# Sine-cosine attention in strips, with angles on values and results, and a lagged memory filter

**Trace summary.** How to read it: one execution, slowest core, us unless ns; L and a number is a source line. 1 busy time by engine, 2 the same in 40 slices (tenths; PEclk the granted TensorE clock), 3 DMA queues, 4 the chain that set the end, 5 groups by cost and what they waited for, 6 DMA issues and landing times. The chain is left out here.

```text
span 2774.5 us, 44124 instructions
## 1 busy us (share of the span) xinstructions
PE 2399.1 (86%) x17708; PEld 1786.6 (64%) x17708; DVE 1440.9 (52%) x1881; ACT 1043.2 (38%) x1823; POOL 452.1 (16%) x318
## 2 busy tenths in 40 slices
PE   5899989788888888997998759999789898699994
PEld 3566666566777565334436549999567666499993
DVE  3455538486675585215987742222477677411114
ACT  2666646333332344442006511111256555233331
POOL 1233210011000100002001012222144310222221
PEclk7999999798787799997999969999799999699996
DMA  6999920031000001000000056666300000545542
GB/s 212 324 332 333 321 77 1 5 115 55 0 1 0 18 1 47 1 0 9 0 0 12 1 198 221 222 219 222 129 2 2 1 16 1 209 162 178 189 157 97
DMA packets 200287, 283.72 MB, mean 102 GB/s; under 512 B 17016, under 2 KB 180360, under 8 KB 187416
## 3 DMA queue, kind: packets, MB, share of 16 engines
q1 hardware_dynamic: 192608, 260.54, 28.7%
q0 software_dynamic: 7488, 20.46, 2.2%
HBM read 209.72 MB, written 71.24 MB: 101 GB/s over the span
## 5 line engine op out<-in xcount | busy, mean ns | idle before, releaser
L2634 PE MATMUL psum<-L_ffn_tile_in,L_ffn_first 128*128 128x128 f32 x2964 | 347.4, 277 | 0.0
L2634 PEld LDWEIGHTS psum<-L_ffn_tile_in,L_ffn_first 128*128 128x128 f32 x2964 | 341.1, 194 | 0.1
L2672 PE MATMUL psum<-L_ffn_second,L_ffn_places 128*128 x1092 | 248.9, 380 | 1.2 <-DVE L_ffn_tile_out L2958 0.7
L2672 PEld LDWEIGHTS psum<-L_ffn_second,L_ffn_places 128*128 128x128 f32 x1092 | 202.0, 191 | 25.7 <-issue 2.0
L623 ACT COPY L_xattn_probsT<-psum 77x512 f32<-77x512 f32 x256 | 135.6, 577 | 83.7 <-PE psum L502 83.7
L2776 ACT ACTIVATE L_ffn_places<-psum,L_ffn_first 128x128 f32<-128x128 f32 x312 | 89.0, 368 | 189.5 <-PE psum L2634 189.5
L502 PE MATMUL psum<-identity,L_xattn_probs 128*77 128x128 f32 x1024 | 140.8, 282 | 15.0 <-ACT L_xattn_probsT L623 14.9
L2596 POOL DMA_INDIRECT L_ffn_out_rows<-L_ffn_tile_out,L_ffn_put_at x78 | 77.0, 987 | 439.1 <-ACT L_ffn_tile_out L2783 226.6
L2958 DVE TENSOR_SCALAR L_ffn_tile_out<-psum,L_ffn_slot 128x256 f32<-128x256 f32 x39 | 18.9, 484 | 248.6 <-PE psum L2672 248.6
L502 PEld LDWEIGHTS psum<-identity,L_xattn_probs 128*77 128x77 f32 x1024 | 117.1, 151 | 35.0 <-ACT L_xattn_probs L616 18.5
L1264 POOL TENSOR_TENSOR L_attn_scores<-L_attn_scores,L_attn_max 128x1024 f32<-128x1024 f32 (+1 forms) x32 | 87.7, 2749 | 228.8 <-DVE L_attn_max L1529 228.8
(11 more groups left out here) (436 smaller groups left out, 4834.1 us busy)
## 6 DMA issues: line engine op xcount, KB each, us to landing
L_ffn_first<-in_L_ffn_first SPq DMA_DIRECT2D x39, 1408.0 KB, 6.3
L_ffn_first<-in_L_ffn_first SPq DMA_DIRECT2D x39, 1028.0 KB, 4.9
rel_scores<-L_attn_by_distance SPq DMA_DIRECT2D x16, 1024.0 KB, 9.2
L_attn_scores<-rel_scores SPq DMA_DIRECT2D x16, 1024.0 KB, 7.8
rel_probs<-L_attn_probs SPq DMA_DIRECT2D x16, 1024.0 KB, 8.2
L_attn_probs_by_distance<-rel_probs SPq DMA_DIRECT2D x16, 1024.0 KB, 7.6
rel_scores<-L_attn_by_distance SPq DMA_DIRECT2D x16, 512.0 KB, 8.7
L_attn_scores<-rel_scores SPq DMA_DIRECT2D x16, 512.0 KB, 7.1
```

Of the source, the lines that this page charges most:

```text
L2634: mm = nc.tensor.matmul(ps[:, bank, o:o + P], first[:, i % W1_BUFS, src[k]:src[k] + P], xT[:, i % 2, k, :], start=(k == 0), stop=(k == KT ...
L2672: mm = nc.tensor.matmul(ps[:, Y_BANK, 0:D], h[:, i % 2, m, :], second[:, bass.ds(e * (MT * D) + m * D, D)], start=(m == 0), stop=(m == MT ...
```

**Old kernel.**

| what | value |
|---|---|
| time, median of 3 runs | 2767.92 us (2765.53 to 2769.45) |
| profiled execution: time, and span of its trace | 2776.32 us, 2774.5 us |
| mean granted TensorE clock over the span | 0.901 |
| TensorE matmul busy over the span | 2399.1 us (86%) |
| VectorE, ScalarE, GpSimd busy over the span | 1440.9, 1043.2, 452.1 us |
| attention without its norm, 699.3 to 918.7 us: PE, DVE, ACT busy, granted clock | 183.82, 132.74, 61.45 us of 219.40, 0.74 |
| memory filter without its norm, 1308.2 to 1456.8 us: PE, DVE, ACT busy, granted clock | 142.32, 129.84, 5.50 us of 148.60, 0.97 |

**Task.**

```python
def _L1_attn_ref(query, Wq, bq, Wk, bk, Wv, bv, Wo, bo):   # 16 heads of 16 channels
    q = softmax(to_heads(query @ Wq + bq)); k = softmax(to_heads(query @ Wk + bk)); v = to_heads(query @ Wv + bv)
    comp_q, comp_k = 1.0 - q, 1.0 - k
    idx = np.pi / 2 * jnp.arange(1, m + 1) / m             # sin, cos of the token's place
    def feat(x):
        return jnp.concatenate([x * sin, x * cos], axis=-1)
    def branch(qf_, kf_):
        kv = jnp.einsum('bhld,bhlm->bhdm', kf_, v)
        z = 1.0 / jnp.maximum(jnp.einsum('bhld,bhd->bhl', qf_, kf_.sum(axis=2)), EPS)
        ...
    # the branches of (q, k) and of (comp_q, comp_k) are added and projected with Wo, bo

def _L2_attn_ref(input_data, W1, bias1, W2, bias2, memory_weights):
    p = jnp.matmul(input_data, W1) + bias1
    # 40 causal taps for each channel, and memory_weights[0] for the rest of the sequence
    p = band + memory_weights[0] * (total - band_sum)
    return jnp.matmul(p, W2) + bias2
```

**Patch.** Attention: the norm is part of the stage. The angles are put on the values, and on the attended results, instead of on the features; queries and keys stay as they are (and their complements 1-q, 1-k). The products of keys and values go to four strips of 32 output rows, each with two heads, and a mask keeps each head's own part; the attended results come from four strips of 32 input rows, into four banks. Shift and scaling of the softmax are on GpSimd. The loop is unrolled into 12 steps, with batches i, i-1, i-2, i-3 and the output of i-4 in one step. Memory filter: the norm is part of the stage; 64 DMAs make copies of the projected channels at four lags, 32 channels x 4 lags in 128 partitions, so that one matmul adds four taps for 32 channels. 28 taps are on TensorE (7 groups) and 12 on VectorE, in two halves of the batches.

```diff
+TAP_GROUPS = 7
...
+    NJ = 4
+    ROWS = P // NJ
+    PAIR = 2 * VC
+    RES_BANK, QK_BANK, V_BANK, KV_BANK = 0, 4, 6, 7
+    YT_BANK, OUT_BANK, QT_BANK = 4, 5, 6
     with Stage(core, name) as st:
+        norm = Norm(st, core.x, core.xn)
...
+                def shift(n):
+                    pool.wait_ge(topped.sem, topped.at(n + 1))
+                    rows = by_head(qk[:, n % 2])
+                    nc.gpsimd.tensor_tensor(rows, rows, over_channels(mx[:]), ALU.subtract).then_inc(shifted.sem, 1)
+                def softmax(n):
+                    pool.wait_ge(totalled.sem, totalled.at(n + 1))
+                    rows = by_head(qk[:, n % 2])
+                    nc.gpsimd.tensor_tensor(rows, rows, over_channels(total[:]), ALU.mult).then_inc(softmaxed.sem, 1)
...
+                def key_values(n):
+                    pe.wait_ge(complemented.sem, complemented.at(n + 1))
+                    pe.wait_ge(v_turned.sem, v_turned.at(n + 1))
+                    if n >= 1:
+                        pe.wait_ge(kv_kept.sem, kv_kept.at(n))
                     for br in range(BR):
+                        for b in range(KT):
+                            o = (br * KT + b) * 2 * PAIR
                             for t in range(TB):
+                                keys = qk[:, n % 2, t, D:2 * D] if br == 0 else comp[:, t, :]
+                                for j in range(NJ):
+                                    h = b * 2 * NJ + 2 * j
+                                    mm = nc.tensor.matmul(ps[j * ROWS:(j + 1) * ROWS, KV_BANK, o:o + 2 * PAIR]
+                                                          .rearrange("p (f c) -> p f c", f=2),
+                                                          keys[:, b * P + j * ROWS:b * P + (j + 1) * ROWS],
+                                                          turned_v[:, n % 2, t, :, h * VC:(h + 2) * VC],
+                                                          start=(t == 0), stop=(t == TB - 1), skip_group_check=True)
                     mm.then_inc(kv_done.sem, 1)
...
+                def attend(n, t):
+                    if t == 0:
+                        pe.wait_ge(kv_kept.sem, kv_kept.at(n + 1))
+                        pe.wait_ge(q_moved.sem, q_moved.at(n + 1))
+                    if 2 * n + t >= 1:
+                        pe.wait_ge(combined.sem, combined.at(2 * n + t))
                     for br in range(BR):
+                        for b in range(KT):
+                            for j in range(NJ):
+                                r = slice(j * ROWS, (j + 1) * ROWS)
+                                mm = nc.tensor.matmul(attended_in(RES_BANK + j)[:, :, br * KT + b, :], qT[r, n % 2, br, b, t * P:(t + 1) * P],
+                                                      kv[r, n % 2, br * KT + b, :].rearrange("p (f c) -> p f c", f=2), start=True, stop=True)
                     mm.then_inc(attended.sem, 1)
...
+                for i in range(STEPS):
+                    if there(i):
+                        project_qk(i)
+                    if i == 0:
+                        pe.wait_ge(loaded.sem, loaded.at(16 * len(loads)))
+                    if there(i - 2):
+                        if i == 2:
+                            pe.wait_ge(norm.normed.sem, norm.normed.at(NCH))
+                        attend(i - 2, 0)
+                    if there(i):
+                        project_v(i)
+                    if there(i - 3):
+                        turn_output(i - 3)
+                    if there(i - 1):
+                        key_values(i - 1)
+                    if there(i - 2):
+                        attend(i - 2, 1)
+                    if there(i - 1):
+                        turn_queries(i - 1)
+                    if there(i - 3):
+                        output(i - 3)
...
+                def complement(n):
+                    act.wait_ge(softmaxed.sem, softmaxed.at(n + 1))
+                    if n >= 1:
+                        act.wait_ge(kv_done.sem, kv_done.at(n))
+                    nc.scalar.activation(comp[:], qk[:, n % 2, :, D:2 * D], ACT.Identity, bias=one[:, 0:1],
+                                         scale=-1.0).then_inc(complemented.sem, 1)
...
+                def weigh_by_sine(n, t):
+                    act.wait_ge(attended.sem, attended.at(2 * n + t + 1))
+                    if 2 * n + t >= 1:
+                        act.wait_ge(combined.sem, combined.at(2 * n + t))
+                    nc.scalar.mul(sine[:], by_angle(0), angle[:, t, 0:1]).then_inc(by_sine.sem, 1)
...
+                def move_queries(n):
+                    act.wait_ge(q_turned.sem, q_turned.at(n + 1))
+                    if n >= 2:
+                        act.wait_ge(attended.sem, attended.at(2 * (n - 1)))
+                    src = ps[:, QT_BANK, :].rearrange("p (b s) -> p b s", b=KT)
+                    nc.scalar.copy(qT[:, n % 2, 0], src)
+                    nc.scalar.activation(qT[:, n % 2, 1], src, ACT.Identity, bias=one[:, 0:1], scale=-1.0).then_inc(q_moved.sem, 1)
...
+                def turn_values(n):
...
+                        for f in range(2):
+                            ins = nc.scalar.mul(turned_v[:, n % 2, t, f, :], v[:, t].rearrange("p h c -> p (h c)"), angle[:, t, f:f + 1])
...
+                def keep_own(n):
                     dve.wait_ge(kv_done.sem, kv_done.at(n + 1))
+                    if n >= 2:
+                        dve.wait_ge(attended.sem, attended.at(2 * (n - 1)))
+                    nc.vector.tensor_tensor(kv[:, n % 2].rearrange("p g (f c) -> p (g f) c", f=2),
+                                            ps[:, KV_BANK, 0:BR * KT * 2 * PAIR].rearrange("p (g c) -> p g c", c=PAIR),
+                                            own[:].rearrange("p (o c) -> p o c", o=1).to_broadcast([P, BR * KT * 2, PAIR]),
+                                            ALU.mult).then_inc(kv_kept.sem, 1)
...
+                def combine(n, t):
+                    dve.wait_ge(by_sine.sem, by_sine.at(2 * n + t + 1))
+                    nc.vector.scalar_tensor_tensor(
+                        out=res[:, t].rearrange("p (j a) c -> p j (a c)", j=NJ), in0=by_angle(1),
+                        scalar=angle[:, t, 1:2], in1=sine[:], op0=ALU.mult, op1=ALU.add).then_inc(combined.sem, 1)
...
 def memory_filter(core, name, w):
...
+    LAGS = 4
+    CB = P // LAGS
+    DVE_TAPS = TAPS - LAGS * TAP_GROUPS
+    WIDTH = LAGS * (TAP_GROUPS - 1) + S
+    HALVES, HB_SEQ, HC = 2, B // 2, NCH // 2
...
+                for h in range(HALVES):
+                    for m in range(KT):
+                        sp.wait_ge(moved.sem, moved.at((h * HC + HC - 1) * KT + m + 1))
+                        for b in range(LAGS):
+                            for s in range(LAGS):
+                                sp.dma_start(lagged[s * CB:(s + 1) * CB, m * LAGS + b, seqs(h), :],
+                                             p[b * CB:(b + 1) * CB, m, seqs(h), LAGS - 1 - s:LAGS - 1 - s + WIDTH]
+                                             ).then_inc(copied[h][m].sem, 16)
...
+                def filter_half(h, m):
+                    pe.wait_ge(copied[h][m].sem, copied[h][m].at(16 * LAGS * LAGS))
+                    for g in range(TAP_GROUPS):
+                        start = LAGS * (TAP_GROUPS - 1 - g)
+                        for c in range(h * HC, (h + 1) * HC):
+                            for b in range(LAGS):
+                                n = m * LAGS + b
+                                mm = nc.tensor.matmul(ps[b * CB:(b + 1) * CB, bank(m, c), :], diagonal[:, n, g, :],
+                                                      lagged[:, n, c * CH // S:(c + 1) * CH // S, start:start + S],
+                                                      start=(g == 0), stop=(g == TAP_GROUPS - 1), skip_group_check=True)
                     mm.then_inc(pe_filtered.sem, 1)
...
+                pe.wait_ge(moved.sem, moved.at(KT * NCH))
+                pe.wait_ge(diagonals.sem, diagonals.at(1))
+                filter_half(0, 0)
+                filter_half(0, 1)
+                filter_half(1, 0)
+                for c in range(HC):
+                    output(c)
+                filter_half(1, 1)
+                for c in range(HC, NCH):
+                    output(c)
...
+                filter_here(0, 0)
+                filter_here(0, 1)
+                filter_here(1, 0)
+                join(0)
+                filter_here(1, 1)
+                for c in range(HC):
+                    add_output(c)
+                join(1)
+                for c in range(HC, NCH):
+                    add_output(c)
```

More of the change, by code:

```diff
@@ L3117, in linear_attention @@
+        res = st.buf("attended", [P, TB, BR * H, VC])
+        z = st.buf("z", [P, TB * BR * H])
+        part = st.buf("branch", [P, TB * NJ, BR, D // NJ])
         y = st.buf("y", [P, TB, D])
         yT = st.buf("yT", [P, KT, S])
[L3119 to L3122, removed]
@@ new lines, in linear_attention @@
```

(173 more changed lines are left out.)

371 lines of the change are left out of this document (164 added, 207 removed).

**Predicted.** It took VectorE to bound the memory filter, and TensorE to be busy 184 of 219 us in the attention at clock 0.74. The sum was 2768 - 57 (filter) - 43 (attention) = 2668 us, range 2625 to 2705.

**Effect.** The changed kernel takes 2616.0 us (median of 4 runs, 2610.55 to 2620.32) against 2768.68 us before (4 runs, 2765.53 to 2772.95).

A forecast was written before the change was run, and what follows sets the result against it.

The forecast's parts named there:

- Memory filter, 57 us forecast: Memory filter: VectorE passes halve from 48 to 24, about 62 us with the sums; 57 us less estimated.
- The price that the forecast took for four strips of 32 output columns: Memory filter on TensorE: 0.95 us a quad at 512 columns, 54 us in all for 56 quads.
- the forecast's rival: Memory filter: strips don't overlap, 224 matmuls take 193 us, filter 65 us longer, program about 2790 us; slower given 0.05.
- Attention, the step that failed: Attention: strips and smaller transposes leave near 20 us a batch, most idle time filled; 43 us less estimated.
- at such a clock: Attention: near 20 us a batch was forecast at the old stage's granted clock of 0.74.
- the forecast's 4 us: Attention: strips shorten the attended products from 6 us a batch to about 4 us.
- the forecast had the norm barely move: Norms of attention and memory filter: both were claimed to barely move, with no gain counted.
- At full clock some 20 us more: Attention: at full clock it would gain some 20 us more than forecast, at half clock nothing.

**Why the prediction was wrong: the right direction, and more than half of the attention's gain missing.**

The prediction had the program 100 us faster, at 2668 us, and it came out about 152 us faster. The direction and the memory filter were right; the attention gained 103 us, where 43 us were forecast.

**Memory filter, 57 us forecast.** Right in the sum. The stage with its norm went from 167.7 to 107.5 us, and with the filter changed alone the program got 54 us faster (48 to 61). VectorE's passes fell from 48 of 2.35 us to 48 of 1.28 us over half the batches. TensorE waited 6.3 us for the copies, where some 10 us were forecast. The price that the forecast took for four strips of 32 output columns, 0.95 us for 512 columns, was scaled from the cross attention's strips, and 0.90 us was measured; one full matmul of 512 columns takes 0.86 us. So the four overlap nearly wholly, and the forecast's rival, that they run one by one (193 us on TensorE), is out: it took 50.2 us. The Trainium skill, "TensorE: Matmul & The Clock Gate", section "Measured speedup vs the span model", gives 2.38 times for three column strips of 512 columns. Here four gave 4 x 0.86 / 0.90 = 3.8 times, and for this kernel the measurement decides.

**Attention, the step that failed.** The forecast said that the strips shorten the attended products from 6 to about 4 us a batch, that the transposes fall to a quarter, that projections and outputs stay, and that a batch would then still take near 20 us "at such a clock", which is the old stage's mean granted clock of 0.74. In the steady part a batch takes 12.1 us, at a clock of 1.00. Over eight batches 20 less 12.1 is 63 us, and that is where the missing 60 us lie. Three terms of TensorE's work were too large or missing. The attended products take 2.2 us; the old ones, unchanged, take 3.8 us once the clock is full, so the forecast's 4 us left nothing for the strips. The products of keys and values, which also went to strips, had no term at all, and they went from 3.7 to 1.3 us a batch. The projections of queries and keys, taken as they were, went from 6.2 us at the old mixed clock to 3.8 us, and the clock alone brings the old ones to 4.2 us.

**The main cause of the measured outcome** is that the attention is now bound by a full-clock TensorE with much less to do: it is busy for 11.4 of the 12.1 us of a batch at clock 1.00, where a batch took 23.9 us and the clock fell to its lower level in each. It takes three things, and they are not independent of each other. By stage length in the traces, 239.1 us before and 136.2 us after:

- The clock, about 33 us in the traces. With nothing but two useless matmuls added to each batch of the old attention but the last, in places where TensorE waited about 1.1 us, the clock went to 1.00 in the steady part, the old attended products from 4.9 to 7.1 us down to 3.8 us, and the stage to 205.9 us. The whole program got 22 us faster by extra work; against another traced execution of the old attention, 230.7 us, the stage is 25 us shorter. In the profile before, the sign is a stretch of 5 us at 2.79 us busy, and behind it a stretch at 5.00 us busy with clock 0.57. The Trainium skill, "TensorE: Matmul & The Clock Gate", section "What's actually happening", says that the throttled state is the default and that activity releases it. The traces agree in direction, with 0.67 at 54.6 us busy of 100 when two batches were under way, and 1.00 at 90.0 us busy of 100 with the added matmuls. The mean busy time alone does not tell the clock, as the kernel before had 0.83 at 88.2 us busy of 100.
- TensorE's work, about 39 us. The strips and the fewer transposes bring it from 16.6 to 11.4 us a batch at full clock. With the strip products issued three times, TensorE has 17.6 us of work a batch, a batch takes 18.2 us and the stage 182.5 us, 46.3 us more. Brought down to the old 16.6 us by a straight line, the stage would be about 175 us, an estimate.
- The order with four batches under way, with the norm inside and less work for VectorE: the about 31 us that are left between 205.9 and 175 us. Two of its parts were seen apart: the first projection starts 15.6 us after the norm begins, where it was 20.1 us (the forecast had the norm barely move), and with the softmax steps back on VectorE the stage was 8.3 us longer. VectorE's own work fell from 16.4 to 10.5 us a batch. At 16.4 us it would hold a batch above 12.1 us whatever TensorE did, so this reduction was needed too; apart from the two softmax steps, no run puts it back.

The split depends on the order in which the three are taken away. Taken first, the deep order is worth nearly everything: with two batches under way and all the small work kept, the stage took 233.8 us, at clock 0.69 over four batches, as TensorE, ScalarE and VectorE then work in turn. How much of that loss is the clock and how much the hand-overs was not run apart. An upper bound for the slower work of TensorE is 4.5 of the 15.2 us a batch, since it was busy for 15.9 us a batch in place of 11.4; this is an estimate.

**"At full clock some 20 us more".** The forecast named the clock as what its range mostly carried, and it had the direction right, but the size too small: 43 us and 20 us more are 63 us, where 103 us were measured. The full clock came on top of a batch of near 20 us that was itself too long, as the products in strips were priced too high or not at all. The range ended at 2625 us, 9 us above the measured median.

**What to carry to other kernels.**

Don't carry a mean granted clock from an old schedule into a forecast of a new one. Price TensorE's work at full clock, ask whether the new schedule still leaves waits of about a microsecond between short matmuls, as in this kernel the fall of the clock went away with them, and forecast both cases. Give every group of products that the change touches a term of its own. Read the period of a pipeline between the same points of two batches in its steady part, as means over all the batches with the drain gave 11.3 and 16.7 us here, where the steady part has 12.1 and 18.2 us. In this kernel the smaller work list paid only with enough independent batches under way to keep the bounding engine busy: the same list gave 136 us with four under way and 234 us with two.

**What the runs showed of the hardware that was not expected.**

- Extra matmuls can shorten a program. Two float32 matmuls of 512 columns a batch, 2.0 us together, in waits of 1.1 us, gave a ratio of 0.9924 (0.9908 to 0.9941).
- Strips are cheap where they are narrow. One full product of 128 input rows, 128 output columns and 68 moving columns took 0.24 us in the old attention at full clock (18.9 us for 160 records, two to a product). Four products of 32 input rows, 128 output columns and 68 moving columns took 11.2 us for 320 records, 0.28 us for four products; four of 128 input rows and 32 output columns took 6.7 us for 320 records, 0.17 us for four.
- GpSimd took 1.93 us for a subtraction of 128x1024 float32 elements with the second operand repeated over 16 channels, and VectorE 1.23 us for the same, so the move costs 57% more time on an engine that had nothing else to do in the steady part.
